# A graph layer on one Trainium2 core: other groups for the counted edge tiles, and a quarter of the row masks made by ScalarE

**Profile.** How to read it: one execution, slowest core, us unless ns; L and a number is a source line. 1 busy time by engine, 2 the same in 40 slices (tenths; PEclk the granted TensorE clock), 3 DMA queues, 4 the chain that set the end, 5 groups by cost and what they waited for, 6 DMA issues and landing times.

```text
span 811.5 us, 9028 instructions
## 1 busy us (share of the span) xinstructions
PE 713.5 (88%) x2917; PEld 428.3 (53%) x2917; DVE 443.0 (55%) x1548; ACT 241.8 (30%) x406; POOL 430.7 (53%) x764
## 2 busy tenths in 40 slices
PE   2989995668799998998995799999999999889986
PEld 1666682124355554454662355656656466357655
DVE  6749679998878886661322502504226316115275
ACT  1343440111322333343121243232433233231601
POOL 5000004787777777776667767765427777763000
PEclk9999996999999999999998699999999999989999
DMA  9211113222233332333453333332213323331004
GB/s 265 80 53 51 55 66 97 72 81 79 76 92 91 92 102 76 92 94 89 128 195 97 92 92 103 89 93 70 61 32 92 104 84 100 96 91 53 1 0 159
DMA packets 39367, 71.67 MB, mean 88 GB/s; under 512 B 8447, under 2 KB 25872, under 8 KB 39312
## 3 DMA queue, kind: packets, MB, share of 16 engines
q0 software_dynamic: 19200, 52.45, 22.4%
q1 hardware_dynamic: 19296, 17.77, 6.8%
q10 hardware_dynamic: 816, 0.79, 0.4%
HBM read 61.23 MB, written 9.75 MB: 87 GB/s over the span
## 4 chain that ended last, share of the span: by engine, by line
PE 60%; DVE 15%; POOL 13%; issue 5%; DMA 4%; ACT 1%; SPq 0%; DVEq 0%; POOLq 0%
PE BIG L1150 19%; POOL ring L941 12%; PE SM L1233 10%; PE AG L1336 6%; PE BIG L1109 6%; PE SM L1317 6%; DVE oh_row L1651 5%; DMA ring<-message_table,rowT 3%; DVE oh_key L1641 3%; PE SM L1120 3%; PE AG L1120 3%; PE BIG L1187 2%; PE BIG L1304 2%; PE BIG L1090 2%; PE SM L1208 2%
## 5 line engine op out<-in xcount | busy, mean ns | idle before, releaser
L941 POOL DMA_INDIRECT ring<-message_table,rowT x400 | 409.0, 1023 | 269.6 <-DMA message_table<-late 118.0
L1336 PE MATMUL AG<-ring,onehot 128*128 128x512 f16 x400 | 105.0, 395 | 25.6 <-DMA ring<-message_table,rowT 25.1
L1233 PE MATMUL SM<-half_b,late 128*128 128x256 f32 x400 | 94.0, 382 | 0.9 <-ACT late L1060 0.6
L1233 PEld LDWEIGHTS SM<-half_b,late 128*128 128x128 f32 x400 | 74.4, 190 | 18.4 <-issue 5.7
L1651 DVE TENSOR_SCALAR oh_row<-iota,lists 128x128 f16<-128x128 f16 x393 | 78.1, 274 | 10.8 <-PE BIG L1304 10.7
L1336 PEld LDWEIGHTS AG<-ring,onehot 128*128 128x128 f16 x400 | 44.2, 116 | 73.1 <-DMA ring<-message_table,rowT 23.8
L1304 PE MATMUL BIG<-oh_key,oh_row 128*128 128x500 f16 (+5 forms) x225 | 65.3, 371 | 19.5 <-DVE oh_row L1651 18.3
L1150 PE MATMUL BIG<-fT,half_a 128*128 128x512 f32 (+1 forms) x192 | 81.6, 580 | 0.0
L1641 DVE TENSOR_SCALAR oh_key<-iota,lists 128x500 f16<-128x500 f16 (+5 forms) x225 | 67.5, 346 | 20.2 <-PE BIG L1304 19.8
L1150 PE MATMUL BIG<-half_b,half_a 128*128 128x512 f32 (+2 forms) x200 | 73.0, 521 | 0.5 <-ACT half_b L1030 0.5
L1014 ACT ACTIVATE half_a<-BIG 128x500 f16<-128x500 f32 (+5 forms) x69 | 37.0, 547 | 114.5 <-PE BIG L1304 112.6
(11 more groups left out here) (199 smaller groups left out, 828.7 us busy)
## 6 DMA issues: line engine op xcount, KB each, us to landing
ring<-message_table,rowT POOLq DMA_INDIRECT x400, 2.8
message_table<-late SPq DMA_DIRECT2D x10, 512.0 KB, 3.5
out<-X SPq DMA_DIRECT2D x24, 128.0 KB
X<-in_x SPq DMA_DIRECT2D x4, 512.0 KB, 6.1
half_a<-in_f SPq DMA_DIRECT2D x1, 1024.0 KB, 5.5
half_b<-in_f SPq DMA_DIRECT2D x1, 1024.0 KB, 10.1
message_table<-late SPq DMA_DIRECT2D x2, 384.0 KB, 2.9
half_a<-in_w_ih_t SPq DMA_DIRECT2D x1, 768.0 KB, 4.1
```

The lines of the kernel that those rows point to most:

```text
L941: nc.gpsimd.indirect_dma_start(ring[:, to * W:(to + 1) * W], None, table, bass.IndirectOffsetOnAxis(ap=rowT[:, t:t + 1], axis=0)).then_inc ...
L1233: last = nc.tensor.matmul(bank, hidden_of(s)[:, c, j * P:(j + 1) * P], F2[:, c, :], start=(c == 0), stop=(c == HC - 1))
L1336: mm = nc.tensor.matmul(AG[w % 2][:, :], hot[:, :, i], ring[:, to:to + W], start=(c == FIRST_OF[w] and i == lo), stop=(c == LAST_OF[w] and ...
```

**Old kernel.**

| | us |
|---|---|
| median of 3 runs | 810.4 (809.53 to 812.89) |
| the profiled execution | 813.29 |
| its span, first to last instruction | 811.5 |

**Reference program.**

```python
x: (3125, 256)   100000 edges: src random, dst sorted and crowded at low nodes, edge_type 0 or 1
def gnn(feat, src, dst, rel, ...):                 # feat = layernorm(x)
    S = feat[src]
    def edge_nn(x, W, b):
        h = relu(x @ W.T + b)
        return relu(h @ W.T + b)
    for r in range(2):
        msgs = where((rel == r)[:, None], edge_nn(S, W_rel[r], b_rel[r]), msgs)
    agg = segment_sum(msgs, dst, num_segments=n_nodes)
    i, f, g, o = split(agg @ W_ih.T + b_ih + b_hh, 4)
    hn = sigmoid(o) * tanh(sigmoid(i) * tanh(g))
    x = relu(hn @ W1.T + b1); x = relu(x @ W2.T + b2)
    return x @ W3.T + b3
def ffn(x, ...):                                   # x = layernorm(x); 1562 of 3125 nodes are taken, 1561 used
    weights = x @ wr + br; idx = top_k(weights, 1562)[:1561]
    y = (gelu(x[idx] @ w1 + b1) @ w2 + b2) * weights[idx]
    return x with y added at idx
x = x + gnn(layernorm(x), ...);  x = x + ffn(layernorm(x))
```

**Modification.** Two things. First, the cost in `windows()` is another one, so that the 393 counted tiles fall into 152 groups instead of 139; most groups of the first 196 tiles have fewer tiles and fewer slots, those of tiles 196 to 355 are the same as before, and of the last 37 one-tile groups four have fewer slots. Second, the row masks of quads 0, 4, 8, ... 96 (25 of 99) are made by ScalarE: four activations `Abs(column number - row)` with a bias column, a wait for them, and one `Relu(1 - that)` over all four tiles. VectorE makes the other 74. Two semaphores take the place of `rows_made`, and TensorE waits for the one of the quad it needs. In ScalarE's list the rows have a longer lead in the model, and again do not stand before their ring slot is free.

```diff
-                    ways.append((best[t + m][0] + k + 1.0, m, k))
+                    ways.append((best[t + m][0] + k * (0.084 + 0.0209 * m) + 0.3, m, k))
...
+        def by_dve(q):
+            return q % 4 != 0
...
-                    vector.append((ahead(i, 6.0, free), 0, ("rows", q)))
+                    if by_dve(q):
+                        vector.append((ahead(i, 6.0, free), 0, ("rows", q)))
+                    else:
+                        scalar.append((ahead(i, 9.0, free), 1, ("rows", q)))
...
+            def make_rows(q):
+                slot = oh_row[:, (q % RR) * 4 * P:(q % RR + 1) * 4 * P]
+                n = min(4, TH - 4 * q)
+                if q == 0:
+                    act.wait_ge(keys_ready, 1)
+                    act.wait_ge(consts, N_CONSTS)
+                if q >= RR:
+                    act.wait_ge(counted, ticked(4 * (q - RR) + 3))
+                for t in range(n):
+                    last = nc.scalar.activation(slot[:, t * P:(t + 1) * P], iota[:, :], ACT.Abs,
+                                                bias=minus_row[:, 4 * q + t:4 * q + t + 1])
+                last.then_inc(rows_apart, 1)
+                made[0] += 1
+                act.wait_ge(rows_apart, made[0])
+                nc.scalar.activation(slot[:, 0:n * P], slot[:, 0:n * P], ACT.Relu, bias=ones[:, 0:1],
+                                     scale=-1.0).then_inc(rows_by_act, 1)
...
-                    pe.wait_ge(rows_made, q + 1)
+                    pe.wait_ge(rows_by_dve if by_dve(q) else rows_by_act, len([o for o in range(q + 1) if by_dve(o) == by_dve(q)]))
...
-                last.then_inc(rows_made, 1)
+                last.then_inc(rows_by_dve, 1)
```

More of the change, by code:

```diff
@@ L469, in build @@
         keys_made = sem("keys_made")
-        rows_made = sem("rows_made")
+        rows_apart = sem("rows_apart")
+        rows_by_act = sem("rows_by_act")
+        rows_by_dve = sem("rows_by_dve")
         counted = sem("counted")
@@ L965, in turn @@
                     nc.scalar.activation(fT[:, c, 0:n], b[:, 0:n], ACT.Copy).then_inc(big_free, 1)
+            made = [0]
+            def make_rows(q):
[14 more added lines that the diff above has]
+                                     scale=-1.0).then_inc(rows_by_act, 1)
             roots(1, 0, blocks(0))
@@ L1023, in _ @@
             for kind, s in scalar_steps:
-                if kind == "evict":
+                if kind == "rows":
+                    make_rows(s)
+                elif kind == "evict":
                     evict(s)
@@ L1288, in count @@
                 if t == 0:
-                    pe.wait_ge(rows_made, 1)
+                    pe.wait_ge(rows_by_act, 1)
                     pe.wait_ge(big_free, at[("big", "window", 0)] - 3)
```

**Forecast.** GpSimd's gathers up to quad 51 were taken to set the end; counting, ScalarE and the plan gave zero, shorter gathers 3.0 us, so 810.4 us became 807.4, with a range of 799 to 816.

**After the run.** The kernel now needs 1.1% less time.

The changed kernel takes 800.4 us in the median of 4 runs (798.1 to 801.5), the kernel before 810.3 in 4 runs beside it (809.5 to 812.9). The ratio is 0.9885, 95% interval 0.9856 to 0.9914: 1.2% faster, 9.9 us. The prediction had 807.4, inside a range of 799 to 816. So the time lies in the range, but the gain is three times the 3.0 us that the sum gave, and the sum has a wrong term.

What follows compares the result with a forecast made beforehand.

Steps and rivals of the forecast that it cites:

- What bounds the kernel: Up to quad 51 GpSimd's gathers set the end, landing it at 446.6 us; counting only has a lead to lose.
- Counting's gain: Up to tile 195, counting comes 10.4 plus at most 3.7 us sooner, all spent waiting for `ring`: zero at the end.
- ScalarE at zero: 25 groups of row masks cost ScalarE 48 to 55 us, absorbed by its room and TensorE's waits: nothing at the end.
- The gathers' own time: Over 208 gathers, less delay beside VectorE's unbroken trains: 1.9 + 1.2 + 1.0 - 1.1 = 3.0 us gained.
- The eight-key trains: Where ScalarE makes the rows up to tile 195, eight keys in one train hold gathers longer: 1.1 us lost.
- Gathers freed: Rival, chance 0.13: the gathers' excess follows row masks and keys more steeply, half goes, 12 us, giving 798.6 us.
- Counting was the bound: Rival, chance 0.06: counting sets the end after all, so 14 us come through, giving 796 us.
- ScalarE late: Slower rival, chance 0.08: ScalarE's rows among evictions make TensorE wait between tiles 196 and 355, giving 818 us.
- The bounds set for quad 51 and for the gathers: Signs: right if quad 51 lands at 444 +- 4 us; wrong if 208 gathers take under 212 or over 228 us.

Runs made afterwards that it cites:

- keys in halves: Kernel before, with VectorE writing each key of more than 350 columns by two instructions: 813.6 us.
- fewer pauses: GpSimd pauses after each 7 quads from the start: 784.7 us on the changed kernel, 800.8 us on the kernel before.
- ScalarE's row masks alone: Changed kernel with the old cost, so the old 139 groups, ScalarE making row masks of each fourth quad: 808.3 us, ratio 0.9988.
- its first half: Kernel before with only the new cost, so 152 narrower groups and all row masks on VectorE: 797.9 us, and 800.9 us beside the changed kernel.
- all keys wide: Changed kernel, but VectorE writes 500 columns for each key of the first 196 tiles: 811.8 us, ratio 1.0022.
- each second quad: Changed kernel, with ScalarE making the row masks of each second quad instead of each fourth: 796.1 us, ratio 0.9820.
- hardly any keys: Changed kernel, but from tile 16 on VectorE writes only 100 columns of each key: 793.7 us, ratio 0.9762.

**Why the prediction was right or wrong, step by step.**

**What bounds the kernel: right.** "The end is set by when quad 51 lands, and that by GpSimd's gathers alone." The column "rest" spans 5.2 us while the end moves by 31. That alone doesn't tell which stream is late: with the keys in halves it is 367.8 too, and there the gathers waited 21.7 us for TensorE and TensorE never for `ring`. But in the thirteen other profiles the idle time ahead of gathers put down to visits is 1.5 us or less, TensorE stops for `ring` at quad 51, and fewer pauses moved the end by about what they saved.

**Counting's gain is worth nothing at the end: right, but it didn't go where the prediction sent it.** The visits of quads 3 and 4, which stand about tile 141 in TensorE's order, came 10.7 and 10.8 us sooner, against 10.4 by the sum, and those of quads 15 and 20 came 14.1 us sooner, against 10.4 + 3.7. But the prediction said that this time would become waits for `ring`, from 210 to 240 us on and 10 us of them or more. The first such stop is at 269.6 us, and with the one at quad 51 they grew only from 16.4 to 18.2 us. The rest went elsewhere: 9.4 us came through at quad 51, because the gathers came sooner too, and waits for evictions took 6.6. Counting alone was worth nothing: see ScalarE's row masks alone, and the change beside its first half.

**ScalarE at zero: right.** A group takes 1.26 + 0.72 = 2.0 us (1.9 to 2.2 was taken), and ScalarE's time rose from 241.8 to 288.4 us, 46.6, a little under the 48 to 55. TensorE's 7.3 us of waits for evictions are new, and none that can be measured reached the end (801.0 us with them, 800.9 without). The Trainium skill, "ScalarE: Activation LUTs", section "Rules for kernel authors", wants such work on VectorE, where a group takes 0.69 us; the trace agrees on the price, and neither side of it reaches this kernel's end.

**The gathers' own time: the term that failed.** The step was "at 10.6 / 59.4 = 0.18 us per us, 1.9 gained". It took the excess as going with the time in which VectorE runs without a gap, so only 10.4 us less of that counted. The whole term came to 3.0 us, and it measured 11.9: 7.0 in the first 34 gathers, where the sum had 1.9 - 1.1; 2.3 in gathers 47 to 64, where it had 1.2; and 2.6 in the others, where it had 1.0 (an eighth of 8; its own stages leave 9.5). In the first 34 the excess goes with the width of the key under way: 11.1 us before (1.0 + 3.7 + 6.4 in gathers 0 to 7, 8 to 15, 16 to 33) and 4.1 after, 0.8 with the keys in halves, 17.6 with all keys wide. For the 4.9 us behind them no experiment shows the cause. The groups of tiles 196 to 355 kept their width, and with wide keys up to tile 195 the excess there was as low, 6.0 us.

I counted, over the first six kernels' traces (before, changed, only narrower groups, only ScalarE's rows, wide keys, each second quad), the gathers that were covered for three quarters of their time by instructions of one sort: beside keys of up to 350 columns 31 gathers took 0.97 us in the mean, beside 400 and 450 columns 58 took 1.15, beside 500 columns 73 took 1.31; beside row masks 101 took 0.98. The prediction had the number in its hand for one width alone, 1.42 us beside 500 columns, and spread it over all VectorE's work. The gathers at 137.1, 139.1, 140.3 and 141.7 us before, beside 400 columns, took 1.63, 0.95, 1.02 and 1.32 us, and were left out of it.

**Which gathers a wide key holds.** Width alone doesn't decide; it also matters where a gather begins. In all 14 traces I took the 208 gathers and the trains beside them, three or more keys in a row without a gap. Of 281 gathers that began between 0.4 us ahead of the start of a train of 400 columns or more and 0.5 us after it, 127 took over 1.2 us. Of 184 that began further into such a train, none did (0.95 us in the mean), and of 87 that began further ahead of one, 6 did. Beside trains of up to 350 columns, 6 of 549 did, wherever they began. I set these limits after seeing the numbers, and no run moves the gathers against the trains on purpose. But the rows shown of the kernel with only ScalarE's row masks fit: its trains of 500 columns start at 147.72, 149.40 and 155.99 us, the gathers beside them 0.03, 0.59 and 0.08 us later, and they took 1.93, 0.95 and 2.93 us.

**The eight-key trains, 1.1 us lost: right, as far as the profiles show.** With 500 columns a train of eight holds a gather 1.04 us longer (2.46 against 1.42 us, narrow groups with wide keys). With the change's narrow keys little of that is left: in the first 34 gathers the two profiles with these trains have 4.1 and 3.8 us of excess, the two without have 2.8 and 2.9. Over all 208 gathers it doesn't show: 209.1 and 207.7 us with these trains, 208.1 and 207.8 without.

**The rivals.** "Gathers freed", 798.6 us at a chance of 0.13, gave nearly the time that was measured, since about half of the excess went (23.6 to 11.7). Its reason was only half right. The Trainium skill, "GPSIMD Engine Reference", section "1. Specifications", says that GpSimd shares its way to SBUF with VectorE; the traces agree that VectorE's work lengthens gathers. But that work given to ScalarE frees them is not borne out by the time of ScalarE's row masks alone (0.9988). "Counting was the bound", 796 us, falls by the run with hardly any keys and by the pauses. "ScalarE late" didn't happen at each fourth quad or at each second.

**The bounds set for quad 51 and for the gathers** (444 +- 4 us; wrong under 212) were the right test: 437.2 and 209.1 us lie outside, and name the failed term.

**What stays open.** Why a gather that begins well inside a train of wide keys passes it in 0.95 us, and one that begins near the train's start can be held to its end. What took off the 4.9 us of excess behind the first 34 gathers. And what in VectorE's write lets a gather in between instructions of 250 columns, and not of 500; no run was made to find the width between them at which the toll begins.

**What to carry to other kernels.**

When a transfer engine's own instruction is the pace of a stage, price a VectorE edit by what it does to that instruction, not by VectorE's busy time: list the slow engine's durations beside each width of its neighbour's work before taking an average. Writing a wide mask in two halves cost VectorE some 0.12 us each (255.9 for 213.9 us of busy time, 361 keys) and took most of the toll off the gathers (23.6 to 5.9 us); narrower groups took off about half (23.6 to 10.7) at no price that shows. And look at the pauses that such an engine takes of its own accord: fewer of them were worth as much as the change (ratio 0.9884 against 0.9885), and the two together 0.9655.

**What the runs showed of the hardware.**

- An indirect gather of 128 rows takes 0.95 us alone. Beside unbroken trains of half-precision compares on VectorE of 500 columns it took 1.42 us where four stand between row masks and 2.46 where eight do (narrow groups with wide keys, 138 to 165 us; elsewhere up to 1.93 and 2.93), but 0.95 where it began more than 0.5 us into the train. Beside trains of 200 and 250 columns, with VectorE busy 59.97 of 60.00 us, it took 0.94 to 1.10 us wherever it began (keys in halves, up to 190 us).
- Seven pauses up to quad 51 instead of twelve, each after 28 gathers instead of 16, cost the gathers little or nothing (206.8 us against 209.1 and 207.7 with the change, 223.0 against 221.0 before) and took 31.2 us of pauses down to 17.1.
